# A DLRM tower's embedding front end: one joined table gathered by samples, the first chunk built on chip, layer 0 in fp32

**Trace summary.** The page is one execution under the profiler, slowest core; times in us unless marked ns, Lnnn a source line. Parts: engine busy times, 40 slices in busy tenths (PEclk is TensorE's granted clock), DMA queues, the critical chain, the costliest instruction groups (busy, mean ns, idle before and its releaser), DMA issues.

```text
span 262.3 us, 3194 instructions; the slowest of 8 cores (258.0 to 262.3 us)
## 1 busy us (share of the span) xinstructions
PE 197.6 (75%) x936; PEld 160.9 (61%) x936; DVE 163.2 (62%) x442; ACT 125.3 (48%) x387; POOL 159.2 (61%) x151
## 2 busy tenths in 40 slices
PE   6270001994991019993899999989999999999996
PEld 6270001894870017781676888858888768887895
DVE  2165000688310069962999979999697999988201
ACT  2132000473030058480886578965577763778102
POOL 5771000069400019998599989999999998798100
PEclk9686555598598558999599999999999999999999
DMA  2431039500055511643002641005449500000000
GB/s 34 106 66 25 23 103 290 162 7 6 34 117 92 88 52 42 86 82 82 12 0 47 94 85 53 0 2 47 67 89 310 214 1 2 1 0 0 2 0 1
DMA packets 9206, 16.58 MB, mean 63 GB/s; under 512 B 1246, under 2 KB 5373, under 8 KB 8805
## 3 DMA queue, kind: packets, MB, share of 16 engines
q1 hardware_dynamic: 8709, 16.26, 26.8%
q0 software_dynamic: 480, 0.12, 0.8%
HBM read 15.96 MB, written 0.42 MB: 62 GB/s over the span
## 4 chain that ended last, share of the span: by engine, by line
DMA 31%; PE 24%; SPq 20%; DVE 19%; issue 3%; POOL 2%; ACT 0%; DVEq 0%; POOLq 0%
DMA l_right<-x_rows 22%; SPq L366 9%; DVE acc L729 8%; DMA b_rows<-in_b 6%; DVE products L680 5%; PE y_ps L882 5%; SPq L383 5%; PE y_ps L883 5%; PE y_ps L886 5%; PE y_ps L939 3%; DMA x_rows<-x_place 3%; SPq L363 2%; SPq L361 2%; DVE w_lo L650 2%; DVE products_lo L688 2%
## 5 line engine op out<-in xcount | busy, mean ns | idle before, releaser
L540 ACT ACTIVATE scaled<-y_ps,x_t 128x128 f32<-128x128 f32 x296 | 84.9, 377 | 35.2 <-PE y_ps L886 34.9
L729 DVE SCALAR_TENSOR_TENSOR acc<-y_ps,x_t,acc 128x128 f32<-128x128 f32 x296 | 83.0, 339 | 6.7 <-PE y_ps L886 6.3
L455 POOL TENSOR_TENSOR scaled<-scaled 128x512 f32<-128x512 f32 x58 | 80.6, 1389 | 10.6 <-ACT scaled L540 5.3
L882 PE MATMUL y_ps<-w_hi,x_hi 128*128 128x512 f32 (+1 forms) x160 | 68.1, 425 | 6.0 <-DVE acc L729 5.9
L883 PE MATMUL y_ps<-w_lo,x_hi 128*128 128x512 f32 (+1 forms) x160 | 63.5, 397 | 0.0
L886 PE MATMUL y_ps<-w_hi,x_lo 128*128 128x512 f32 (+1 forms) x160 | 63.2, 395 | 0.0
L882 PEld LDWEIGHTS y_ps<-w_hi,x_hi 128*128 128x128 f32 x160 | 30.9, 193 | 15.1 <-DVE acc L729 8.2
L680 DVE TENSOR_TENSOR products<-l_left,l_right 117x512 f32<-117x512 f32 (+1 forms) x25 | 22.0, 882 | 27.8 <-DMA l_right<-x_rows 27.8
L883 PEld LDWEIGHTS y_ps<-w_lo,x_hi 128*128 128x128 f32 x160 | 31.1, 194 | 6.7 <-issue 0.2
L886 PEld LDWEIGHTS y_ps<-w_hi,x_lo 128*128 128x128 f32 x160 | 30.8, 192 | 6.8
L530 ACT ACTIVATE products_hi<-products 117x512 fp32r<-117x512 f32 (+1 forms) x28 | 16.5, 594 | 27.4 <-DVE products L680 27.2
(11 more groups left out here) (113 smaller groups left out, 283.1 us busy)
## 6 DMA issues: line engine op xcount, KB each, us to landing
l_right<-x_rows SPq DMA_DIRECT2D x6, 546.0 KB
w_sb<-in_w SPq DMA_DIRECT2D x1, 2496.0 KB, 13.5
g_sb<-in_w SPq DMA_DIRECT2D x1, 1280.0 KB, 34.5
g_sb<-in_w SPq DMA_DIRECT2D x1, 1216.0 KB, 16.0
l_right<-x_rows SPq DMA_DIRECT2D x6, 156.0 KB
l_right<-x_rows SPq DMA_DIRECT2D x3, 273.0 KB
x_place<-in_wt SPq DMA_DIRECT2D x1, 768.0 KB, 18.5
l_left<-x_rows SPq DMA_DIRECT2D x3, 234.0 KB
```

What stands on the lines that cost most here:

```text
L455: nc.gpsimd.tensor_tensor(total, total, scaled[:, k, n, :], ALU.add).then_inc(pool_step, 1)
L540: end = nc.scalar.activation(scaled[:, g % 2, i, m * H:(m + 1) * H], y_ps[:, (NBANK * g + n) % YRING, m * H:(m + 1) * H], ACT.Copy, scale= ...
L729: nc.vector.scalar_tensor_tensor(into, y, x, into, ALU.mult, ALU.add).then_inc(stepped, 1)
L882: mm(out, hi, w1_hi[:, cols], start=True, stop=False)
```

**Old kernel.**

| | us |
|---|---|
| time, median of 3 (lowest, highest) | 265.32 (264.53, 265.53) |
| profiled execution: span of the slowest core | 262.3 |
| spans of the 8 cores in it | 258.0 to 262.3 |
| busy PE, DVE, ACT, POOL | 197.6, 163.2, 125.3, 159.2 |

**Reference program.**

```python
e = jnp.stack([tbl_f[ids[:, f]] for f in range(39)], axis=1)        # [B, 39, 16]; tables of 1000 to 125000 rows
def _cin_layer(X0, Xi, W, b):                                       # H = 128
    Wr = W.reshape(H, F0_, Fi)
    return jnp.einsum('hjk,bjd,bkd->bhd', Wr, X0, Xi) + b[None, :, None]
Xi = X0
for W, b in Ws:                                                     # three layers
    Xi = _cin_layer(X0, Xi, W, b)
    res.append(Xi.sum(axis=2))
z = jnp.concatenate(res, axis=1)
h = jnp.concatenate([z, dense_ctx], axis=1)
h = jnp.maximum(h @ W_top1 + b_top1, 0.0)
h = jnp.maximum(h @ W_top2 + b_top2, 0.0)
y = h @ W_top3
```

**Change tried.** All 39 fields lie in one joined table. The 128 samples are cut into 8 sets ("pairs" of groups) of 16; a gather fetches 8 fields (7 in the last) of 16 samples, one row of 64 bytes in each partition, so there are 5 gathers a pair and 40 in all. The first 20 are issued at the start, the other 20 two a group in groups 0 to 9, ahead of GpSimd's sums. Pair 0 is turned into the first chunk on chip: rows are masked into their columns and placed by five fp32 matmuls, and spread to the left and right layouts by one fp32r matmul each, high and low halves stacked in partitions. The other pairs are written to x0_rows by 8 DMAs each and loaded as before, in chunks of 4 groups after two of 2. Layer 0 is one fp32 matmul for a product. ScalarE scales 4 banks of every group (15 fields) and makes the diagonals, VectorE takes 24 fields in four accumulators; three buffers stand where two did. The layer 0 multiply of each chunk is now on VectorE alone.

```diff
+PS, FB = 16, 8
+NP = BT // PS
+NB = -(-F // FB)
+FIELDS = [min(FB, F - FB * i) for i in range(NB)]
+PAIR = PS * D
...
-CHUNKS = ((0, 2), (2, 6), (6, 10), (10, 14), (14, 16))
...
+PAIRS_FIRST = 4
+GATHERS_A_GROUP = 2
...
+ACT_BANKS = (0, 3, 6, 9)
+ACT_LAST = (0, 2, 4, 6)
+LAG = 2
+CONTRACT_AT = 1
...
+SHORT = Plan({(1, 1): (0, 1), (1, 2): (2,), (1, 4): (3,), (1, 5): (4, 5), (1, 7): (6,)},
+             {(1, 3): (0, 1), (1, 5): (2,), (1, 6): (3,), (1, 7): (4,), (1, 8): (5, 6)}, (1, 6), (1, 8))
+LONG = Plan({(1, 1): (0,), (1, 5): (1,), (2, 1): (2,), (2, 5): (3,), (2, 8): (4,), (3, 1): (5,), (3, 4): (6,)},
+            {(1, 4): (0,), (1, 8): (1,), (2, 4): (2,), (2, 8): (3,), (3, 2): (4,), (3, 4): (5,), (3, 7): (6,)}, (3, 6), (3, 8))
...
+            sp.dma_start(ids_sb[:, :, :], a["ids"]).then_inc(ids_loaded, 16)
+            sp.dma_start(w0a_sb[:, :, :], a["w0a"]).then_inc(w0_loaded, 16)
+            sp.dma_start(w0b_sb[:, :, :], a["w0b"]).then_inc(w0_loaded, 16)
+            for k in range(NBANK // 2):
+                cols = slice(cols_of(2 * k).start, cols_of(2 * k + 1).stop)
                 sp.dma_start(w1_sb[:, cols], a["w1"][:, cols]).then_inc(w1_loaded[k], 16)
+            def store(u):
+                sp.wait_ge(gathered[u], 16 * NB)
+                for i in range(NB + WRAP):
+                    i, row = (i, FB * i) if i < NB else (i - NB, F + FB * (i - NB))
+                    sp.dma_start(bass.AP(x0_rows, row * COLS + PAIR * u, [[D, PS], [COLS, FIELDS[i]], [1, D]]),
+                                 got[0:PS * FIELDS[i], u, i, :]).then_inc(stored[u], 16)
+            def load_l0(q):
                 at, w = 128 * CHUNKS[q][0], WIDTH[q]
...
+            def load_l0(q):
                 at, w = 128 * CHUNKS[q][0], WIDTH[q]
+                for u in PAIRS_OF[q]:
+                    sp.wait_ge(stored[u], 16 * (NB + WRAP))
+                if q >= 2:
+                    sp.wait_ge(products_made, NT0 * (q - 1))
+                if q >= 3:
+                    sp.wait_ge(x0_t_kept, q - 1)
                 for delta in range(ND):
+                    sp.dma_start(l0_left[F * delta:F * (delta + 1), q % 2, 0:w], bass.AP(x0_rows, at, [[COLS, F], [1, w]])).then_inc(left_loaded[q], 16)
+                if q >= 2:
+                    sp.wait_ge(products_made, NT0 * q)
+                for delta in range(ND):
+                    sp.dma_start(l0_right[F * delta:F * (delta + 1), :, 0:w],
+                                 bass.AP(x0_rows, delta * COLS + at, [[COLS, F], [ND * COLS, NT0], [1, w]])).then_inc(right_loaded[q], 16)
             for q in range(1, Q):
+                for u in PAIRS_OF[q]:
+                    store(u)
+                load_l0(q)
+                if q == 2:
+                    for dst, src in ((wt1_sb[:, :, :], a["wt1"]), (wt1d_sb[:, :], a["wt1d"]), (dense_sb[:, :], a["dense"]),
+                                     (wt2_sb[:, :, :], a["wt2"]), (wt3_sb[:, :], a["wt3"]), (w2_sb[:, :, :], a["w2"])):
+                        sp.dma_start(dst, src).then_inc(late_loaded, 16)
             sp.wait_ge(out_kept, 1)
...
+            def gather(u, i):
+                at = 0 if u == 0 else u
+                done = first_gathered[i] if u == 0 else gathered[at]
                 pool.indirect_dma_start(
+                    out=got[0:PS * FIELDS[i], u, i, :], out_offset=None, in_=a["tables"],
+                    in_offset=bass.IndirectOffsetOnAxis(ap=row_of[0:PS * FIELDS[i], NB * u + i:NB * u + i + 1], axis=0),
+                ).then_inc(done, 16)
+            pool.wait_ge(rows_made, 1)
+            for u in range(PAIRS_FIRST):
+                for i in range(NB):
+                    gather(u, i)
+            later = [(u, i) for u in range(PAIRS_FIRST, NP) for i in range(NB)]
             pool.wait_ge(consts_loaded, 16)
...
+                for u, i in later[GATHERS_A_GROUP * g:GATHERS_A_GROUP * (g + 1)]:
+                    gather(u, i)
...
+                nc.gpsimd.tensor_tensor(total, total, acc[:, k, :], ALU.add).then_inc(pool_step, 1)
                 done += 1
                 pool.wait_ge(pool_step, done)
+                nc.gpsimd.tensor_tensor(total[:, 0:2 * H], total[:, 0:2 * H], total[:, 2 * H:], ALU.add).then_inc(pool_step, 1)
+                done += 1
+                pool.wait_ge(pool_step, done)
+                if g >= KEEP:
+                    pool.wait_ge(g_made, g - KEEP + 1)
                 nc.gpsimd.tensor_tensor(x2[:, k, :], total[:, 0:H], total[:, H:2 * H], ALU.add).then_inc(x2_made, 1)
...
+            act.wait_ge(x0_made, 1)
+            nc.scalar.activation(x0_twice[:, :], x0_ps, ACT.Copy).then_inc(x0_hi_made, 1)
+            act.wait_ge(x0_lo_made, 1)
+            nc.scalar.activation(x0_first[:, :], x0_ps[0:F, :], ACT.Copy).then_inc(x0_first_made, 1)
             act.wait_ge(first_spread, 1)
+            nc.scalar.activation(l0_left[:, 0, 0:W_FIRST], y_ps[0:P0, left_bank, 0:W_FIRST], ACT.Copy).then_inc(first_left_kept, 1)
+            for n in range(4):
+                split_w1_hi(n)
...
+            def make_diag(g, bs):
+                for b in bs:
+                    nc.scalar.activation(diag[:, g % KEEP, 0:F, b], x0_t[:, g, :], ACT.Copy, scale=mask[:, b:b + 1]).then_inc(diag_made, 1)
...
+            nc.vector.tensor_tensor(row_of[:, :], ids_sb[:, 0, :], ids_sb[:, 1, :], ALU.add).then_inc(rows_made, 1)
+            dve.wait_ge(w0_loaded, 32)
+            nc.vector.tensor_tensor(w0_sb[:, :, :], w0a_sb[:, :, :], w0b_sb[:, :, :], ALU.add).then_inc(w0_folded, 1)
+            def split_w1_lo(n):
+                dve.wait_ge(w1_hi_made, n + 1)
+                nc.vector.tensor_tensor(w1_lo[:, cols_of(n)], w1_sb[:, cols_of(n)], w1_hi[:, cols_of(n)].bitcast(fp32), ALU.subtract).then_inc(w1_lo_made, 1)
             dve.wait_ge(consts_loaded, 16)
...
+                    right = y_ps[0:P0, right_bank[t], 0:w]
                 else:
...
+                        into = acc[:, k, m * H:(m + 1) * H]
+                        if i > 0:
+                            dve.wait_ge(stepped, step - JB + 1)
+                        first = scaled[:, k, 0, m * H:(m + 1) * H] if m < FIRST_J else b1_rows[:, :]
+                        nc.vector.scalar_tensor_tensor(into, y_ps[:, (NBANK * g + n) % YRING, m * H:(m + 1) * H], x0_t[:, g, j:j + 1],
+                                                       first if i == 0 else into, ALU.mult, ALU.add).then_inc(stepped, 1)
                         step += 1
...
+            warm(WARM_FIRST, warm_ps)
+            pe.wait_ge(place_made, 1)
+            for i in range(NB):
+                p = PS * FIELDS[i]
+                pe.wait_ge(apart_made, i + 1)
+                end = mm(x0_ps, place[0:p, i, :], apart[0:p, i, :], start=i == 0, stop=i == NB - 1)
+                if i < NB - 1:
+                    warm(WARM_GATHER, warm_ps)
+            end.then_inc(x0_made, 1)
+            warm(WARM_GATHER, warm_ps)
+            pe.wait_ge(spread_made, 2)
+            pe.wait_ge(x0_lo_made, 1)
+            mm(y_ps[0:P0, left_bank, 0:W_FIRST], spread[:, 0, :], x0_twice[:, :], start=True, stop=True).then_inc(first_spread, 1)
+            for t in range(NT0):
+                if right_bank[t] == left_bank:
+                    pe.wait_ge(first_left_kept, 1)
+                if right_bank[t] in right_bank[:t]:
+                    pe.wait_ge(products_made, right_bank.index(right_bank[t]) + 1)
+                mm(y_ps[0:P0, right_bank[t], 0:W_FIRST], spread[:, 1 + t, :], x0_twice[:, :], start=True, stop=True).then_inc(first_spread, 1)
+            def turn_x0(q):
+                g0, g1 = CHUNKS[q]
+                if q == 0:
+                    pe.wait_ge(x0_first_made, 1)
+                else:
+                    pe.wait_ge(left_loaded[q], 16 * ND)
+                for g in range(g0, g1):
+                    rows = x0_first[:, :] if q == 0 else l0_left[0:F, q % 2, :]
+                    at = (0 if q == 0 else FS * SB) + F * (g - g0)
+                    end = nc.tensor.transpose(g_ps[:, at:at + F], rows[:, 128 * (g - g0):128 * (g - g0 + 1)], eye[0:F, 0:F])
                 end.then_inc(x0_t_made, 1)
...
-                mm(out, w0_hi[:, t, :], hi, start=t == 0, stop=False)
-                mm(out, w0_hi[:, t, :], lo, start=False, stop=False)
-                mm(out, w0_lo[:, t, :], hi, start=False, stop=t == NT0 - 1).then_inc(products_used, 1)
+                pe.wait_ge(products_made, NT0 * q + t + 1)
+                mm(x1_ps[:, 0:WIDTH[q]], w0_sb[:, t, :], products[:, t, 0:WIDTH[q]], start=t == 0, stop=t == NT0 - 1).then_inc(products_used, 1)
...
+        "tables": np.concatenate([np.asarray(inputs[f"tbl_{f}"]) for f in range(F)]),
```

More of the change, by code:

```diff
@@ L30 @@
            1000, 12500, 1000, 1000, 12500, 125000]
[L31 to L53, removed]
+BASE_OF = [sum(ROWS_OF[:f]) for f in range(F)]
+PS, FB = 16, 8
[3 more added lines that the diff above has]
+PAIR = PS * D
 ND = 3
@@ L58 @@
 P0 = ND * F
+WRAP = -(-(ND * NT0 - 1) // FB)
 ROWS = F + ND * NT0 - 1
+DROWS = F + WRAP * FB
```

(252 more changed lines are left out.)

359 lines of the change are left out of this document (92 added, 267 removed), and 8 rows, old and new, of tables (LATER, SECOND).

**Outcome.** Slower: a run takes 13.0% more time than it did.

| | before, us | after, us |
|---|---|---|
| time, median (lowest, highest) | 265.32 (264.53, 265.99) | 300.77 (298.15, 312.5) |
| span of the slowest core in the profiled execution | 262.3 | 296.3 |
| busy PE, DVE, ACT, POOL | 197.6, 163.2, 125.3, 159.2 | 194.5, 139.2, 116.8, 119.2 |

The kernel became slower, by a ratio of 1.130 with a 95% interval of 1.123 to 1.137. There are five runs of each. The ratio is taken over the undisturbed executions alone; in the others, such as the two of over 309 us, one die was over 1% slower than the other at a lower granted clock.

A forecast was written before the change was run, and what follows sets the result against it. Late loads from x0_rows were to return the 66 us won at the start: 34 us start + 130 groups + 70 stalls + 12 borders and clock + 18 tail + 3 beyond the span = 267 us, range 243 to 287.

The forecast's parts named there:

- the last gathers of each later chunk: GpSimd issues them behind its sums while VectorE waits: 33 us of stall at chunk (12,16), 25 us at (8,12).
- the pace of a group: Layer 1 loop: 8.1 us a group, 130 us for 16, with fp32 layer 0 adding some 0.4 us.
- the stalls at the early chunks: Waits for rows loaded late: 8 us at chunk (4,8) and 4 us at chunk (2,4).
- the start: Before layer 1: it should flow near 34 us instead of about 100, 66 us won that go back into stalls.
- The groups' term: Layer 1 loop: 130 us for 16 groups, plus 12 us for chunk borders and lower clock.
- stalls at layer 0 multiplies: VectorE's waits for late loads at chunks (2,4), (4,8), (8,12) and (12,16): 70 us in all.
- tail: Behind the last group: stays at 18 us.
- The strongest case for the other side: Load alone in its queue takes 10 us, not 20; three stalls shrink, about 238 us; chance of faster 0.43.
- The clock: After each stall: a lower granted clock, costing 12 us together with the chunk borders.

The follow-up runs named there:

- the four altered kernels: The kernel after with later gathers five a group (261.3 us), weights for the end loaded later (303.9 us), both (256.2 us), or layer 0 in one pass (290.6 us).

**Why the prediction was wrong.**

The prediction said 267 us with a range of 243 to 287, and the kernel took 300.8. The kernel became slower because the last gathers of each later chunk are issued too late: two stalls of 25 and 34 us behind them. Those were foreseen. (Chunk (8,12) is the groups 8 to 11 of the 16, and so on; a stall is VectorE's wait at the first layer 0 multiply of the chunk.) The sum missed by 34 us in three other terms: the pace of a group with layer 0 in it, the stalls at the early chunks, and the start, which was counted as if it were won whatever comes behind it.

Two cores of the profiled execution show where 32 of the 34 us are; the rest lies between the span and the time. The groups' term is the 130 us for the groups and the 12 us for chunk borders and clock; it is measured from the first layer 1 matmul to the last, less the waits at layer 0 multiplies.

| | predicted, us | core 7 | core 3 |
|---|---|---|---|
| start of layer 1 | 34 | 44.7 | 25.6 |
| stalls at layer 0 multiplies | 70 | 73.9 | 91.9 |
| groups, borders and clock | 142 | 157.0 | 157.3 |
| tail | 18 | 20.7 | 20.8 |
| sum, the span | 264 | 296.3 | 295.6 |

**The main cause of the slowdown, late gathers.** The prediction named the last gathers of each later chunk, which GpSimd issues behind its sums while VectorE already waits for the rows that come of them: 25 us of stall at chunk (8,12) and 33 us at chunk (12,16). Core 7 stood still for 25.0 and 33.8 us there. The links came out too: from GpSimd's last gather at 110.2 us the rows landed by 113.9, the stores took 6.4 us where 5 were counted, and the load, from the issue of its left rows at 120.4 us, 21 us where 20 were. The chip confirmed the cause: with the later gathers issued five a group in groups 0 to 3, and nothing else changed, the kernel took 261.3 us instead of 300.8 and the two stalls fell to 12.2 and 6.7 us. These 40 us are more than all of the 35 us that the change lost to the kernel before, which took 264.9 us beside that run.

**The first miss: the pace of a group.** The prediction took 8.1 us a group for all sixteen, in which layer 0 in fp32 was 0.4 us a group, an estimate with no row behind it. The stretches of core 7 between two contractions, one with layer 0 in it and one without (columns as in the windows above):

```profile
151.31:161.34 10.03, 9.39 (x37) 6.59 (x36) 8.35 (x27) 6.37 (x26) 7.27 (x7) 1.00 0.03 2
...
254.65:262.03 7.38, 7.38 (x34) 5.99 (x32) 6.06 (x25) 6.40 (x26) 5.07 (x5) 1.00 0.00 0
```

Only the last ones run at 7.4 us, as in the kernel before. The eight groups from 4 to 11 took 81.8 us on core 7 with the two stalls taken off, 10.2 a group and 2.1 more than was taken; 17 us in all. In the kernel before, the two such stretches that were read took 8.5 and 8.7 us. What ran ahead of them, 4.2 groups, took 47 us without its stall, against 34 at 8.1 a group; with the last ones faster than counted, the groups cost 27 us above 130, where 12 were set aside. A run with layer 0 in one pass took 290.6 us, so 10 us go to the fp32 passes. In that run TensorE waited 1.5 us for VectorE, which ran without a gap, in the last group of chunk (8,12); what holds the other groups beyond the fp32 passes was not isolated.

**The second miss: the stalls at the early chunks.** They were put at 4 us for chunk (2,4) and 8 us for chunk (4,8), together 12. On core 7 the multiply of chunk (4,8) alone waited 15.1 us. On core 3, whose layer 1 began 19 us earlier (26 us instead of 45), it waited 14.4 us and that of chunk (2,4) 13.4, and all the waits at layer 0 multiplies sum to 91.9 us, against 73.9 on core 7:

```profile
DVE products L483 <- issue: 91.9, 4, 37.1
```

The step that failed here is that the load was taken as 20 us whatever runs beside it, and that of the half as wide chunk (2,4) as cheap. The right rows of both are 819 packets (three DMAs of 273 KB in packets of 1 KB, or of 546 KB in packets of 2 KB). The narrow ones ran at some 43 per us (0.35 MB from 32 to 40 us on core 3), the wide ones in the kernel before at 41 to 43 (from 105 to 120 us on cores 5 and 3), so both take about 20 us. Beside the weights a packet took 266 ns on the mean (core 3, 62 to 76 us: 73.8% of 16 engines' time over 621 packets) and 306 ns from 76 to 86 us, against 169 ns in the load of chunk (8,12) from 125 to 135 us, and the load of chunk (4,8) took 27 us. Moving the weights behind the next load made that one 27 to 30 us long instead of 19 to 22, and the kernel took 303.9 us.

**The third miss: the start.** Layer 1 was put at 34 us. Its first matmul ran at 26 to 27 us on four cores and at 42 to 46 on the other four, yet all eight began the multiplies of chunk (4,8) at 85 to 92 us and ended at 290 to 296. Between them stand two loads from x0_rows one after the other, the second of which waits for the products of the first, since they share one buffer. So an earlier or later first chunk hardly moves the end: up to 20 us of start became at most 7 us at chunk (4,8). The sum added the start and the stalls as if they were independent: together they were put at 104 us, and were 119 on core 7 and 118 on core 3.

**The strongest case for the other side** was a load of 10 us, alone in its queue, and 238 us. On the four cores that were read the load took 19 to 22 us at chunk (8,12) and 27 to 28 at chunk (4,8), so it did not come. With the start and the pace as they were, even that would have given about 271 us (an estimate: 300.8 less three times 10).

**The clock** was seen in the right places: it was 0.57 to 0.60 of full speed in the holes, where TensorE had little to do, and 0.90 to 0.93 in the stretches behind them. What it cost was not measured apart from the chunk borders.

**The load's rate.** The Trainium skill, "DMA: Bandwidth & Descriptors", section Specifications, gives 512 B as the smallest transfer for line rate. The loads of 1 KB packets ran at about 44 GB/s a core, far below the 290 GB/s that this core's weight loads reached in single slices, so here being above 512 B was not enough.

What stays open is what the packet rate of some 40 per us comes from, and the pace of groups with layer 0 beyond the fp32 passes.

**What to carry to other kernels.**

Where work for a later stage is spread over the loop of a busy engine, count from the consumer back: issue, landing, store, load, and compare the sum with the group in which it is issued. A prefetch that the program issues in the same group that consumes it is a stall of its whole chain, here 34 us. A faster start was worth little here (20 us of it became at most 7) until the next thing that gates the loop has been moved with it, and it pays to compare cores that started at different times before counting on it.

**What the runs showed of the hardware.**

On four of the eight cores, all of one die, the first step after the placing matmuls came 11 to 18 us late, with VectorE and ScalarE idle from 18 to 31 us and TensorE (on core 7) from 20.2 to 37.2. ScalarE's copy of the first chunk on core 0 and on core 7, with the idle time before it in brackets:

```profile
20.21 0.38 ACT L374 ACTIVATE x_twice<-g_ps 123x256 fp32r<-123x256 f32 x1 [11.12 <-PE g_ps L567]
```

```profile
36.22 0.38 ACT L374 ACTIVATE x_twice<-g_ps 123x256 fp32r<-123x256 f32 x1 [28.77 <-remote]
```

On core 7 the last placing matmul is recorded at 19.2 us. In the runs of the four altered kernels, on another chip, the late cores were of the other die (0 to 3). What held it was not found; "remote" is another core or a queue that the profile doesn't know.

Loads from x0_rows ran at a nearly constant number of packets, some 43 per us with 1 KB each and 41 to 43 with 2 KB in the kernel before, so the half as wide chunk took as long as the full one.
